# First attention of a fused decoder: the causal term moves from a TensorE product to a VectorE addition

**Trace summary.** The page is one execution under the profiler, slowest core; times in us unless marked ns, Lnnn a source line. Parts: engine busy times, 40 slices in busy tenths (PEclk is TensorE's granted clock), DMA queues, the critical chain, the costliest instruction groups (busy, mean ns, idle before and its releaser), DMA issues. The chain is left out here.

```text
span 1494.5 us, 26382 instructions
## 1 busy us (share of the span) xinstructions
PE 1044.7 (70%) x8170; PEld 768.3 (51%) x8170; DVE 1095.1 (73%) x1496; ACT 892.8 (60%) x1359; POOL 432.1 (29%) x430
## 2 busy tenths in 40 slices
PE   1712089769999559999999997553555999749006
PEld 1301057546666338888888886323332777524006
DVE  5999977536666568888888887869556677667894
ACT  1522155447777558888888885463224888627773
POOL 4166500425656630000000000545124667310000
PEclk9955579889999679999999999786777999959557
DMA  3000000111100210000000000000010111000001
GB/s 133 0 0 0 0 1 0 36 38 36 32 22 18 68 47 1 0 0 0 0 0 0 0 0 1 0 0 0 0 40 0 36 36 35 2 0 0 0 0 56
DMA packets 33693, 23.85 MB, mean 16 GB/s; under 512 B 1721, under 2 KB 32473, under 8 KB 33498
## 3 DMA queue, kind: packets, MB, share of 16 engines
q1 hardware_dynamic: 33336, 20.14, 4.9%
q10 hardware_dynamic: 290, 2.85, 0.5%
HBM read 10.80 MB, written 2.10 MB: 9 GB/s over the span
## 5 line engine op out<-in xcount | busy, mean ns | idle before, releaser
L1432 PE MATMUL psum<-experts_split 128*128 128x512 f32 x512 | 203.8, 398 | 2.4 <-DVE experts_split L1346 2.4
L1335 DVE TENSOR_TENSOR x_norm<-x_norm,psum 128x1024 f32<-128x1024 f32 x128 | 156.2, 1221 | 62.9 <-ACT x_norm L1392 54.2
L1433 PE MATMUL psum<-experts_split 128*128 128x512 f32 x512 | 200.4, 391 | 0.0
L1434 PE MATMUL psum<-experts_split 128*128 128x512 f32 x512 | 200.3, 391 | 0.0
L1392 ACT ACTIVATE x_norm<-psum,pack 128x512 f32<-128x512 f32 x256 | 174.0, 689 | 43.5 <-PE psum L1434 42.8
L973 DVE TENSOR_REDUCE attention<-psum 128x16 f32<-128x1232 f32 x64 | 92.2, 1441 | 105.5 <-PE psum L1102 105.5
L1346 DVE TENSOR_TENSOR experts_split<-x_norm,experts_split 128x1024 fp32r<-128x1024 f32 x128 | 155.3, 1222 | 0.2
L1397 ACT ACTIVATE experts_split<-x_norm 128x1024 fp32r<-128x1024 f32 x128 | 135.2, 1062 | 16.9 <-DVE x_norm L1335 16.7
L1051 ACT ACTIVATE attention<-psum 128x512 f32<-128x512 f32 x192 | 110.9, 595 | 36.2 <-PE psum L1109 35.6
L1109 PE MATMUL psum<-pack,attention 128*128 128x128 f32 x768 | 113.2, 284 | 6.7 <-ACT attention L1051 1.5
L1125 PE MATMUL psum<-attention 128*32 128x128 f32 x3072 | 111.9, 279 | 6.3
(11 more groups left out here) (286 smaller groups left out, 2237.5 us busy)
## 6 DMA issues: line engine op xcount, KB each, us to landing
pack<-in_pack ACTq DMA_DIRECT2D x1, 2716.0 KB
attention<-attention SPq DMA_DIRECT2D x16, 154.0 KB
attention<-kv SPq DMA_DIRECT2D x16, 154.0 KB
out<-x_res SPq DMA_DIRECT2D x8, 256.0 KB, 2.3
x_norm<-in_w_fc SPq DMA_DIRECT2D x12, 128.0 KB, 2.2
x_norm<-in_w_proj SPq DMA_DIRECT2D x12, 128.0 KB, 2.2
attention<-in_ctx_tokens SPq DMA_DIRECT2D x8, 154.0 KB
attention<-attention SPq DMA_DIRECT2D x8, 104.0 KB
```

Source lines behind the costliest of these rows:

```text
L1335: dve.tensor_tensor(g, g, bank(4 + e % 2).unsqueeze(1).broadcast_to([128, 2, W]), ALU.mult).then_inc(dw.sem, 1)
L1432: pe.matmul(out, w_hi, x_lo, start=start, stop=False)
L1433: pe.matmul(out, w_lo, x_hi, start=False, stop=False)
L1434: return pe.matmul(out, w_hi, x_hi, start=False, stop=stop)
```

**Old kernel.**

| what | value |
|---|---|
| median of 3 runs | 1496.28 us |
| time of the profiled execution | 1496.32 us |
| span in its trace | 1494.5 us |
| busy over the span: PE / DVE / ACT / POOL | 1044.7 / 1095.1 / 892.8 / 432.1 us |
| first attention, stretch 420 to 460 us: PE / DVE / ACT / POOL busy | 38.40 / 25.98 / 29.24 / 24.40 us |
| the same stretch: granted TensorE clock | 1.00 |
| second attention, stretch 1200 to 1240 us: PE / DVE busy | 37.95 / 29.24 us |
| first and last start of a causal product (L1098, 32 batches) | 326.6 and 486.1 us |

**Reference program.**

```python
def _L0_xattn_ref(queries, keys, values, Wq, bq, Wk, bk, Wv, bv, Wo, bo):
    q = (queries @ Wq.T + bq).reshape(N, L, H, -1)      # N=32, L=128, H=16, D=8
    k = (keys @ Wk.T + bk).reshape(N, S, H, -1)         # S=77
    v = (values @ Wv.T + bv).reshape(N, S, H, -1)
    sm = jnp.einsum('nlhd,nshd->nlhs', q, k) / math.sqrt(D)
    causal_mask = jnp.triu(jnp.ones((L, S), dtype=bool), k=1)
    sm = jnp.where(causal_mask[None, :, None, :], -jnp.inf, sm)
    sm = jax.nn.softmax(sm, axis=-1)
    attn = jnp.einsum('nlhs,nshd->nlhd', sm, v)
    return attn.reshape(N, L, H * D) @ Wo.T + bo
```

**Patch.** In the first attention the four bf16 products of a batch are gone, with the bf16 copies of the causal term and of the identity. VectorE now does three passes over the 1232 scores of a partition where it did two: it adds the fp32 causal term while it reads the banks and writes `shifted`; it takes the maximum from `shifted`; it subtracts the maximum in place in `shifted`. TensorE may overwrite the banks once the addition is done (before: once the difference was done). In the second attention the operations are the same; the wait for the exponential of batch n-2 stands ahead of the maximum and not behind it, and its maximum raises the semaphore by 2 to keep both attentions' counts alike.

```diff
--- before.py
+++ after.py
@@ -841,12 +841,10 @@
     oT, y = (xl[:, rest + i * 2 * T:rest + (i + 1) * 2 * T].rearrange("p (q t) -> p q t", q=2) for i in range(2))
     bias = mem.take(C)
     bias_row = mem.take(C)
-    causal_b = mem.take(GS // 2).bitcast(BF16)
-    ident_b = mem.take(64).bitcast(BF16)
+    causal_heads = mem.mat("causal", 0, S).unsqueeze(1).unsqueeze(1)
     context = Context(nc, mem, ctx, tokens, kv) if causal else None
     norm = Norm(nc, mem, ctx, f"at{layer}n", mem.x)
     masks = sem("masks")
-    setup = sem("setup") if causal else None
     cleared, padded = sem("cleared"), sem("padded")
     bias_pe, bias_dve = sem("bias_pe"), sem("bias_dve")
     rows_loaded = [sem("v_rows0"), sem("v_rows1")]
@@ -857,7 +855,7 @@
     k_split = sem("k_split")
 
     e = steps("pe_scores", " ".join(f"S{n}" for n in range(NB)))
-    d = steps("dve_scores", " ".join(f"max{n} sub{n}" for n in range(NB)))
+    d = steps("dve_scores", " ".join(f"add{n} max{n} sub{n}" for n in range(NB)))
     a = steps("act_exp", " ".join(f"exp{n}" for n in range(NB)))
     ef = steps("pe_out", " ".join(f"T{n}0 T{n}1 T{n}2 O{n}" for n in range(NB)))
     af = steps("act_out", " ".join(f"p{n}0 p{n}1 p{n}2" for n in range(NB)))
@@ -950,11 +948,6 @@
             for s in (d, dm):
                 dve.sem_inc(s.sem, s.credit())
             if causal:
-                dve.tensor_copy(causal_b.rearrange("p (j s) -> p j s", j=4),
-                                mem.mat("causal", 0, S).unsqueeze(1).broadcast_to([128, 4, S])).then_inc(setup, 1)
-                dve.tensor_copy(ident_b, mem.mat("ident")).then_inc(setup, 1)
-
-            if causal:
                 dve.wait_ge(bias_pe, 1)
                 dve.tensor_tensor(bias_row[0:1, :], mem.row("bo0"), bank(6)[0:1, 0:C], ALU.add).then_inc(bias_dve, 1)
             else:
@@ -970,11 +963,19 @@
             def first(it, n):
                 dve.wait_ge(e.sem, e.done(it, f"S{n}"))
                 dve.wait_ge(d.sem, n_of(d, it, "sub", n - 2))
-                dve.tensor_reduce(by_group(mx[:, n % 2].unsqueeze(2))[:, :, :, 0], scores, AX.X, ALU.max).then_inc(d.sem, 1)
-                dve.wait_ge(d.sem, d.done(it, f"max{n}"))
                 dve.wait_ge(a.sem, n_of(a, it, "exp", n - 2))
-                dve.tensor_tensor(by_group(shifted[:, n % 2]), scores,
-                                  by_group(mx[:, n % 2].unsqueeze(2).broadcast_to([128, H, S])), ALU.subtract).then_inc(d.sem, 1)
+                heads = scores if not causal else shifted[:, n % 2]
+                top = mx[:, n % 2].unsqueeze(2)
+                if causal:
+                    dve.tensor_tensor(by_group(shifted[:, n % 2]), scores, causal_heads.broadcast_to([128, 4, GH, S]), ALU.add).then_inc(d.sem, 1)
+                    dve.wait_ge(d.sem, d.done(it, f"add{n}"))
+                    dve.tensor_reduce(mx[:, n % 2], heads, AX.X, ALU.max).then_inc(d.sem, 1)
+                    dve.wait_ge(d.sem, d.done(it, f"max{n}"))
+                    dve.tensor_tensor(heads, heads, top.broadcast_to([128, H, S]), ALU.subtract).then_inc(d.sem, 1)
+                else:
+                    dve.tensor_reduce(by_group(top)[:, :, :, 0], scores, AX.X, ALU.max).then_inc(d.sem, 2)
+                    dve.wait_ge(d.sem, d.done(it, f"max{n}"))
+                    dve.tensor_tensor(by_group(shifted[:, n % 2]), scores, by_group(top.broadcast_to([128, H, S])), ALU.subtract).then_inc(d.sem, 1)
 
             def weighed(it, n, final=False):
                 dve.wait_ge(ef.sem, ef.done(it, f"O{n}"))
@@ -1082,24 +1083,19 @@
                 queries(it)
             pe.wait_ge(norm.act.sem, norm.act.done(NIT - 1, "ready1"))
             pe.wait_ge(aq.sem, aq.done(NIT - 1, "q1"))
-            if causal:
-                pe.wait_ge(setup, 2)
             pe.wait_ge(padded, 1)
             pe.wait_ge(masks, 16)
 
             def score(it, n):
                 pe.wait_ge(g.sem, g.done(it, f"km{n}"))
-                pe.wait_ge(d.sem, n_of(d, it, "sub", n - 1))
+                pe.wait_ge(d.sem, n_of(d, it, "add" if causal else "sub", n - 1))
                 pe.wait_ge(gl.sem, gl.done(it, f"lo{n // CH}"))
                 lhs_hi, lhs_lo = (v[:, n // CH, n % CH] for v in (q_hi, q_lo))
                 rhs_hi, rhs_lo = (v[:, n % 2].rearrange("p j s -> p (j s)") for v in (km_hi, km_lo))
-                if causal:
-                    for grp in range(4):
-                        pe.matmul(bank(grp)[:, 0:GS], ident_b, causal_b, start=True, stop=False)
                 for k, (lhs, rhs) in enumerate(((lhs_hi, rhs_lo), (lhs_lo, rhs_hi), (lhs_hi, rhs_hi))):
                     for grp in range(4):
                         rows = slice(32 * grp, 32 * grp + 32)
-                        last = pe.matmul(bank(grp)[:, 0:GS], lhs[rows], rhs[rows], start=(k == 0 and not causal), stop=(k == 2))
+                        last = pe.matmul(bank(grp)[:, 0:GS], lhs[rows], rhs[rows], start=(k == 0), stop=(k == 2))
                 last.then_inc(e.sem, 1)
 
             def turn(it, n, k):
```

**Forecast.** TensorE was taken to bound the first attention's loop at about 5.1 us a batch; after the change a two-batch loop adds +5 to +6 us and the lengthened difference +6 to +13, about +16 us: 1512 us, range 1502 to 1521.

**After the run.** Slower: a run takes 1.6% more time than it did.

The changed kernel takes 1522.14 us (median of 4 runs, 1518.46 to 1524.25) beside 1496.54 us of the kernel before: a ratio of 1.0164, with a 95% interval of 1.014 to 1.0189. It is slower by about 25 us.

The account below looks back on a forecast made before the run.

Parts of the forecast that it names:

- The products' saving: First attention, TensorE: removing the causal products takes away 0.62 us a batch, 32 x 0.62 = 20 us with nothing else.
- The third pass: First attention, VectorE: a further pass of 1232 elements, about 1.47 us, brings a batch to 5.3 us, +5 to +6 us.
- loop over two batches: First attention: scores, three VectorE passes, exponential, turns to weights, then scores of n+3; 10.5 us, 5.23 a batch.
- VectorE was not full: First attention: with the difference lengthened, VectorE itself would be nearly full, with little slack left.
- The all-SBUF difference: First attention, VectorE: beside GpSimd's masks the difference takes 0.4 to 0.8 us longer, half counted a batch, +6 to +13 us.
- The way to a faster kernel: First attention: short SBUF passes keep the loop under TensorE's 4.5 us, time falls 20 us to 1476 us; faster 0.07.

**Why the prediction had the direction, and one term too small and laid on the wrong engine.**

**Main cause.** The change is slower by 25 us (ratio 1.0164) because the work that it gives VectorE costs about 45 us and what it takes from TensorE is worth 20. The 45 are two things, by the ratios of the table. The third VectorE pass in the chain from scores to exponential costs 27 us. The new difference reads both operands from SBUF, and such an operation and GpSimd's operations wait for each other: that costs 17 to 18 us. In the profiled executions the first attention's loop shows 40.4 us of the 45 (181.1 us in the changed kernel, 140.7 without a causal term).

| first attention | time | ratio to before | us a batch |
|---|---|---|---|
| no causal term: two passes, all from the banks | 1477.19 us | 0.9863 | 4.54 |
| two passes, the difference all-SBUF (zeros in place of the maximum) | 1507.01 us | 1.0059 | 5.55 |
| three passes, none all-SBUF (a second maximum for the difference) | 1502.69 us | 1.0042 | 5.22 |
| the changed kernel: three passes, the difference all-SBUF | 1522.14 us | 1.0164 | 5.84 |

The two costs do not simply add up. With two passes the all-SBUF difference alone cost 29.8 us, and then the third pass only about 15 more. The 27 and 18 hold for the order in which the pass comes first, which is also the prediction's order. The 27 also contain a small gain, since the scores' banks come free a pass earlier than before: with three passes, none all-SBUF, and the banks held to the end the kernel took 1506.4 us (ratio 1.0062), some 3 us more.

A slower clock is not the cause of the second cost. In the changed kernel the granted clock fell in places, but from 475 to 510 us it was 1.00, and there a batch took 5.74 us. In the second-maximum kernel, at 1.00 from 460 to 490 us, it took (491.1 - 460.4)/6 = 5.13 us. The distance is 0.61 us, as good as the 0.62 over the whole loop.

**The products' saving.** The prediction took 32 x 0.62 = 20 us. With the causal term left out altogether the kernel took 1477.19 us beside 1497.61, a saving of 20.4. In the loop it was 0.56 us a batch on average, 17.4 us in all. This step was right but for the 3 us that lie outside the loop.

**The third pass.** The prediction built a loop over two batches: scores of batch n+1, three passes of VectorE, exponential, TensorE's turns and weights of n+1, then the scores of n+3. It came to 5.2 to 5.3 us a batch and +5 to +6 us over the kernel before. With the all-SBUF pass replaced by one of equal length that reads one operand, the kernel took 5.22 us a batch and 1502.69 us beside 1497.21, that is +5.5. The loop over two batches was right, and so was its length. That the microseconds came out so close is partly luck: in the traces the loop grew by only 3.6 us (161.7 against 158.1), 0.12 us a batch where 0.15 to 0.2 were forecast, and the rest of the 5.5 lies outside it and was not placed. The loop was also tested from TensorE's side: 0.62 us of products put back into the changed kernel lengthened a batch by 0.30 us and the kernel by about 10 us, half of 32 x 0.62. Work that lies once in a loop over two batches counts half. VectorE was not full: its work is about 4.9 us of the 5.84 a batch (three passes at 1.47 from start to start, and about 0.5 for the last product and the statistics).

**The all-SBUF difference: the term that was mis-sized.** The prediction expected it to take 0.4 to 0.8 us longer beside GpSimd, and counted half of that a batch, +6 to +13 us. Measured: with the maximum in SBUF 1523.22 us, with the same maximum in a PSUM bank and nothing else different 1506.4 us, so 16.8 us. (In both, TensorE may overwrite the banks only after the difference.) From the second-maximum kernel to the changed one it is 1.22% or 18 us. The sum was therefore +16 us where +25 was measured, and the time fell 1 us beyond the range. What failed is where the lengthening lands. The difference itself grew by only 0.22 us in the median (1.66 us against 1.44). The larger part fell on GpSimd: the addition to the residual, alone 0.46 us, took up to 1.70, and the first key mask, alone 0.71, up to 1.91. The prediction had treated GpSimd as a disturber and not as a link. GpSimd's queue holds the addition to the residual, then the key masks, and the masks release TensorE's scores. Before the change TensorE waited at most 0.4 us for the masks in the loop; after it up to 1.3 us, 14 times between 340 and 530 us. In the pair of batches from 422.32 to 434.45 us the longer difference (0.25 us) and TensorE's wait for the masks (1.26 us) make 1.5 of the 1.7 us by which the pair exceeds two batches of the second-maximum kernel. The prediction counted only the first kind, 0.4 to 0.8 us a pair. Its own evidence held the second kind too: in the stretch before the change from which it took VectorE's 1.17 us, GpSimd's operation had grown from 0.72 to 1.17 us.

One clash in the changed kernel's timeline, VectorE's difference above and GpSimd's addition below. The addition was held like this in 3 of 32 batches; in 10 others the first key mask, next in the queue, was held instead:

```profile
430.21 1.44 DVE L974 TENSOR_TENSOR attention<-attention 128x1232 f32<-128x1232 f32 x1
430.27 1.70 POOL L942 TENSOR_TENSOR x_res<-x_res,x_norm 128x128 f32 x1 [2.45 <-ACT x_norm L1045]
```

The Trainium skill, page "SBUF — State Buffer", section "Who interferes with whom", says that a VectorE instruction with two SBUF inputs contends with a GpSimd instruction that reads SBUF, and that one with at most one SBUF input, outside the modes that use two ports, does not contend. The same page of the Trainium skill, section "SBUF: two separate sides", says that whichever of the two starts first has the shared pair of ports for its whole length. The traces agree: the addition, which started after the difference, ended 0.32 us after it, and with the maximum in PSUM no such GpSimd addition took over 0.471 us and the difference took 1.44 us throughout. The remark of the Trainium skill, in its section "Who interferes with whom", that `tensor_reduce` never contends on this chip agrees too: the maximum from SBUF took 1.435 to 1.440 us in all 32 batches, and with two such maxima a batch no GpSimd addition took over 0.466 us.

**The way to a faster kernel.** The prediction's way to a faster kernel, with a chance of 0.07, was that passes reading SBUF are short. The maximum over 1232 elements took 1.44 us from SBUF and 1.44 us from the banks, so reading SBUF instead of the banks made nothing shorter.

**What to carry to other kernels.**

Before a product is moved to another engine, follow the chain that the new pass enters around its whole loop, over as many batches as it spans. Here TensorE was 95% busy at 5.10 us a batch, its work fell by 0.6 us, and still a loop of 5.22 us a batch took over. An elementwise VectorE operation whose operands both lie in SBUF should be held against GpSimd's queue: ask what GpSimd releases, for the wait may fall on it and not on VectorE. If one small operand can lie in PSUM the clash is gone, as 16.8 us showed here.

**What the runs showed of the hardware that I had not expected.**

- The exclusion cost more in the kernel with the shorter loop. With two passes and an all-SBUF difference a batch took 5.55 us against 4.54 without, 1.0 us more; with three passes 5.84 against 5.22, 0.6 more. In the two-pass kernel the two engines met in the same phase batch after batch.
- In the changed kernel the batches alternate: the additions start at 422.32 and 427.29, 4.97 us apart, and the next one follows the scores that begin only at 433.54. A mean of 5.84 us a batch hides this.
- In the changed kernel the granted clock fell in places inside the loop. Why is open: less work of TensorE is not enough, for the two-pass kernel with the all-SBUF difference kept 1.00 from 380 to 420 us with TensorE busy 29.55 us, where the changed kernel had 0.91 with 31.62. Below are the stretches 380 to 420 us, before and then after (busy us and instructions of PE, PEld, DVE, ACT, POOL; clock; DMA share; GB/s). What the fall costs was not isolated. It does not carry the result: the two-pass kernel with the all-SBUF difference was slowed with its clock at 1.00 from 380 to 460 us, and so was the kernel with the products put back.

```profile
380.00:420.00 40.00, 38.01 (x611) 26.75 (x610) 26.23 (x32) 28.62 (x56) 23.50 (x34) 1.00 0.13 34
```

```profile
380.00:420.00 40.00, 31.62 (x506) 24.32 (x506) 32.76 (x34) 25.15 (x50) 26.27 (x28) 0.91 0.09 24
```
